# AdaLN attention with a 16-expert layer: another order of the first loads and of the first layernorm's statistics, and five late weight loads issued by ScalarE instead of SyncE

## The diff under test

1. First loads. `wmod` comes in two parts (the columns of the first layernorm, 512 of 1536, ahead of x; the rest behind). x comes in pieces of 1, 1, 2, 2, 2 batches instead of 2, 2, 2, 2. `ident` and `wqkv` are issued by ScalarE on its own queue, and raw weights 0 and 1 come after the small constants.
2. Step -2. VectorE takes the statistics of batch 0 and applies them, then reads the columns of `mod`; the statistics of batch 1 follow. GpSimd clears the padding of `probs` one step later, behind its first rotation.
3. Statistics of the other batches are taken three at a time, of batches 2 to 4 in step -1 and 5 to 7 in step 0, ahead of the rows and the head norms, and their reciprocal roots in one instruction for three.
4. Late raw weights. Experts 13 to 17 are loaded by ScalarE inside its units, three units after the split of the expert whose place they take has been started; experts 16 and 17 change places with each other. SyncE goes straight from raw weight 12 to the loads of the routed rows.
5. Some semaphores are merged.

```diff
-STAGED = {9: 17, 10: 16, 11: 15, 12: 14, 15: 17}
+STAGED = {9: 17, 10: 16, 11: 15, 12: 14, 15: 17, 16: -2, 17: -1}
...
+LOAD_AT = {HIGH_AT[BEFORE[n]] + 3: n for n in range(EARLY, NE) if BEFORE[n] in HIGH_AT}
...
-def load_raw(sp, a, w, n):
+def load_raw(eng, a, w, n):
 
     if BEFORE[n] is not None:
-        split_done(sp, w, BEFORE[n])
-    sp.dma_start(unsplit(w, n), a["w_raw"][n]).then_inc(w.raw_in[PLACE_OF[n]], 16)
+        split_done(eng, w, BEFORE[n])
+    eng.dma_start(unsplit(w, n), a["w_raw"][n]).then_inc(w.raw_in[PLACE_OF[n]], 16)
...
+        LOADS = [range(0, 1), range(1, 2), range(2, 4), range(4, 6), range(6, 8)]
+        STATS = {-1: range(2, 5), 0: range(5, 8)}
...
             sp.dma_start(ct[:], a["ct"]).then_inc(s.c_in, 16)
-            sp.dma_start(wmod, a["wmod"]).then_inc(s.wmod_in, 16)
+            sp.dma_start(wmod[:, :, 0:2 * HID], a["wmod"][:, :, 0:2 * HID]).then_inc(s.wmod_in, 16)
+            load_x(0)
...
-            load_x(0)
-            load_raw(sp, a, w, 0)
-            load_raw(sp, a, w, 1)
-            sp.dma_start(ident[:], a["ident"]).then_inc(s.w_in, 16)
-            sp.dma_start(wqkv[:], a["wqkv"]).then_inc(s.w_in, 16)
             sp.dma_start(rope[:], a["rope"]).then_inc(s.w_in, 16)
+            load_x(1)
+            sp.dma_start(wmod[:, :, 2 * HID:6 * HID], a["wmod"][:, :, 2 * HID:6 * HID]).then_inc(s.wmod_rows_in, 16)
             sp.dma_start(mask_f[:], a["mask"]).then_inc(s.w_in, 16)
             sp.dma_start(wo[:], a["wo"]).then_inc(s.wo_in, 16)
             sp.dma_start(wgate[:], a["wgate"]).then_inc(s.wo_in, 16)
+            load_x(2)
+            load_raw(sp, a, w, 0)
+            load_raw(sp, a, w, 1)
...
-            for b in range(1, B // 2):
-                load_x(b)
+            for j in range(3, len(LOADS)):
+                load_x(j)
...
 # GpSimd, step b
-                    first_rstd(0)
-                    pool.wait_ge(s.w_in, 64)
+                    first_rstd(range(0, 1))
+                    first_rstd(range(1, 2))
+                    pool.wait_ge(s.w_in, 32)
...
-                if b + 3 < B:
-                    first_rstd(b + 3)
-                if b == -2:
+                if b in STATS:
+                    first_rstd(STATS[b])
+                if b == -1:
                     pool.wait_ge(s.cols_mm, 1)
                     pool.wait_ge(s.rows_mm, 1)
                     pool.memset(probs[:, :, :, SC:PC], MASKED_P).then_inc(s.probs_set, 1)
...
 # ScalarE
+            act.dma_start(ident[:], a["ident"]).then_inc(s.id_in, 16)
+            act.dma_start(wqkv[:], a["wqkv"]).then_inc(s.wq_in, 16)
...
 # VectorE, step b
                     layernorm1_stats(0)
                     layernorm1_apply(0)
+                    columns()
                     dve.wait_ge(s.wqkvh_done, 1)
                     dve.tensor_tensor(wqkvl[:], wqkv[:], wqkvh[:].bitcast(F32), ALU.subtract).then_inc(s.wqkvl_done, 1)
                     split_h(0)
+                    layernorm1_stats(1)
+                    layernorm1_apply(1)
...
                 if lead:
                     mean_square(b + 1)
+                for n in STATS.get(b, ()):
+                    layernorm1_stats(n)
...
-                if b + 3 < B:
-                    layernorm1_stats(b + 3)
                 if lead:
                     normed_qk(b + 1)
...
-                if b + 3 < B:
+                if b >= -1 and b + 3 < B:
                     layernorm1_apply(b + 3)
...
 # TensorE, step -2, ahead of the rows of mod
+                    pe.wait_ge(s.wmod_rows_in, 16)
...
 # SyncE, expert layer
-        for n in range(EARLY + 2, 16):
-            load_raw(sp, a, w, n)
+        for n in range(EARLY + 2, NE):
+            if n not in LOAD_AT.values():
+                load_raw(sp, a, w, n)
...
         for i in range(TILES):
-            if i in (10, 11):
-                load_raw(sp, a, w, 6 + i)
...
 # ScalarE, unit u
+            if u in LOAD_AT:
+                load_raw(act, a, w, LOAD_AT[u])
```

More of the change, by code:

```diff
@@ L182, in build @@
         stage = {n: nc.alloc_sbuf_tensor_at(f"w_stage{n}", [P, RAW], F32, offset=address(nc, low) + 4 * (n - SHARED) * WE)
-                 for n in sorted(set(STAGED.values()))}
+                 for n in sorted(set(STAGED.values())) if n > 0}
         routed = nc.alloc_sbuf_tensor_at("w_routed", [P, E, WE], F32R, offset=address(nc, low))
@@ L276, in attention @@
         stats = sb("stats", [P, QT, 6])
-        mv = sb("mv", [P, QT, 2])
-        veps = sb("veps", [P, QT])
+        mv = sb("mv", [P, NT, 2])
+        veps = sb("veps", [P, NT])
         veps2 = sb("veps2", [P, QT])
         meansq = sb("meansq", [P, QT * NG])
-        rstd = sb("rstd", [P, QT])
+        rstd = sb("rstd", [P, NT])
         xhat = sb("xhat", [P, QT, HID])
@@ L334, in attention @@
         s = named({n: sem(n) for n in (
-            "c_in w_in wmod_in wo_in ct_tanh_done ct_silu_done cols_mm rows_mm cols_done rows_copied rows_neg_done "
-            "rows_sign_done rows_sign2 rows_done rows_stored x1_stored zeros_set heads_zeroed consts_set pool_consts probs_set wqkvh_done wqkvl_done woh_done wol_done "
+            "c_in id_in wq_in w_in wmod_in wmod_rows_in wo_in ct_tanh_done ct_silu_done cols_mm rows_mm cols_done rows_copied rows_gates "
+            "rows_done rows_stored written zeros_set pool_consts probs_set wqkvh_done wqkvl_done woh_done wol_done "
             "stats_done mv_done var_eps rstd_done xhat_done xhat_t ht_done hth_done htl_done qkv_mm qkv_done rcos_done rsin_done "
@@ L340, in attention @@
             "stats2_done mv2_done var2_eps rstd2_done xhat2_done scaled2_done h2_done h2_t h2t_done logits_mm gate_done").split()})
-        x_in = [sem(f"x_in{b}") for b in range(B // 2)]
+        LOADS = [range(0, 1), range(1, 2), range(2, 4), range(4, 6), range(6, 8)]
+        x_in = [sem(f"x_in{j}") for j in range(len(LOADS))]
         mod_in = [sem(f"mod_in{p}") for p in range(2)]
+        STATS = {-1: range(2, 5), 0: range(5, 8)}
         f = experts(nc, a, out, mod_rows, x1d, rows_d, y_d, hrow, ident, tab, w, r, g, sc_ps, qkv_ps, tp, pv, sem, s)
@@ L357, in _, with load_x @@
         def _(sp):
+            def load_x(j):
+                b = LOADS[j]
+                src = a["x"][b.start:b.stop].rearrange("b (t p) h -> p (b t) h", p=P)
+                sp.dma_start(x1[:, b.start * QT:b.stop * QT], src).then_inc(x_in[j], 16)
             sp.dma_start(ct[:], a["ct"]).then_inc(s.c_in, 16)
-            sp.dma_start(wmod, a["wmod"]).then_inc(s.wmod_in, 16)
-            def load_x(b):
-                src = a["x"][2 * b:2 * b + 2].rearrange("b (t p) h -> p (b t) h", p=P)
-                sp.dma_start(x1[:, 2 * b * QT:(2 * b + 2) * QT], src).then_inc(x_in[b], 16)
+            sp.dma_start(wmod[:, :, 0:2 * HID], a["wmod"][:, :, 0:2 * HID]).then_inc(s.wmod_in, 16)
+            load_x(0)
             def load_mod(b, p):
@@ L391, in store_x1 @@
                 sp.wait_ge(s.x1_done, b + 1)
-                sp.dma_start(x1d[b * QT:(b + 1) * QT].rearrange("t p h -> p t h"), x1[:, b * QT:(b + 1) * QT]).then_inc(s.x1_stored, 16)
+                sp.dma_start(x1d[b * QT:(b + 1) * QT].rearrange("t p h -> p t h"), x1[:, b * QT:(b + 1) * QT]).then_inc(s.written, 16)
             load_raw(sp, a, w, 2)
@@ L404, in _ @@
             for e in range(E):
-                sp.dma_start(rows_d[e * CAP:e * CAP + P], zeros[:]).then_inc(s.heads_zeroed, 16)
+                sp.dma_start(rows_d[e * CAP:e * CAP + P], zeros[:]).then_inc(s.written, 16)
             store_x1(B - 2)
             store_x1(B - 1)
-            sp.wait_ge(s.x1_stored, 16 * B)
-            sp.wait_ge(s.heads_zeroed, 16 * E)
+            sp.wait_ge(s.written, 16 * (B + E))
             sp.wait_ge(s.gate_done, B)
@@ L421, in first_rstd @@
             def first_rstd(b):
-                pool.wait_ge(s.var_eps, b + 1)
-                pool.tensor_tensor(rstd[:], veps[:], minus_half[:, 0:QT], ALU.pow).then_inc(s.rstd_done, 1)
+                part = slice(b.start * QT, b.stop * QT)
+                pool.wait_ge(s.var_eps, b.stop)
+                pool.tensor_tensor(rstd[:, part], veps[:, part], minus_half[:, 0:len(b) * QT], ALU.pow).then_inc(s.rstd_done, len(b))
             def rotate_sin(b):
@@ L495, in _ @@
         def _(act):
+            act.dma_start(ident[:], a["ident"]).then_inc(s.id_in, 16)
+            act.dma_start(wqkv[:], a["wqkv"]).then_inc(s.wq_in, 16)
             act.wait_ge(s.c_in, 16)
             act.activation(ct_tanh[:], ct[:], ACT.Tanh, scale=0.5).then_inc(s.ct_tanh_done, 1)
-            act.wait_ge(s.w_in, 64)
+            act.wait_ge(s.wq_in, 16)
             act.activation(wqkvh[:], wqkv[:], ACT.Copy).then_inc(s.wqkvh_done, 1)
@@ L553, in step @@
                 if b == -2:
+                    act.wait_ge(s.w_in, 32)
                     act.activation(mask[:], mask_f[:], ACT.Copy).then_inc(s.mask_set, 1)
+                    act.wait_ge(s.id_in, 16)
```

(34 more changed lines are left out.)

## The program it belongs to

```python
mod = (silu(c) @ wmod).reshape(8, 6, 1, 256)        # sa, ca, ga, sb, cb, gb
h = layernorm(x) * (1 + ca) + sa
x = x + ga * attention(h, Wq, Wk, Wv, Wo)           # RoPE, q/k/v normalised per head, capped scores
h = layernorm(x) * (1 + cb) + sb
scores = sigmoid(h @ gate_w.T) + expert_bias        # best 2 of 4 groups, then 4 of their experts
y = sum over the 4 chosen of w_e * (silu(h @ w1_e) * (h @ w3_e)) @ w2_e
z = (silu(h @ sw1) * (h @ sw3)) @ sw2               # the shared experts
x = x + gb * (y + z)                                # ga, gb held away from zero (at least 0.25)
```

## The kernel as it stood

| | before |
|---|---|
| median of 3 runs | 556.94 us |
| the profiled execution, own time | 558.7 us |
| its span | 556.4 us |
| granted TensorE clock, mean | 0.834 |
| TensorE busy | 423.6 us (76%) |
| VectorE busy | 384.3 us (69%) |
| GpSimd busy | 256.1 us (46%) |
| ScalarE busy | 244.1 us (44%) |
| 16 DMA engines, mean rate | 125 GB/s |

### One profiled run, no edit

How to read it: one execution, slowest core, us unless ns; L and a number is a source line. 1 busy time by engine, 2 the same in 40 slices (tenths; PEclk the granted TensorE clock), 3 DMA queues, 4 the chain that set the end, 5 groups by cost and what they waited for, 6 DMA issues and landing times.

```text
span 556.4 us, 10596 instructions
## 1 busy us (share of the span) xinstructions
PE 423.6 (76%) x2841; PEld 387.4 (70%) x2841; DVE 384.3 (69%) x1179; ACT 244.1 (44%) x569; POOL 256.1 (46%) x266
## 2 busy tenths in 40 slices
PE   2638887788967765295845696999999999999653
PEld 2326885767857564194835585899999999989542
DVE  1377796987977662239655385977777777756998
ACT  1347365353560501232313374666666666655210
POOL 1153460615866577305371003544444444444990
PEclk9975896977986856569776798999999999999775
DMA  8404203201130319102532514344444444438942
GB/s 306 128 2 148 81 10 138 65 29 48 55 123 24 110 42 324 64 19 83 215 126 78 153 50 167 110 142 142 142 141 140 138 141 142 144 120 277 395 161 85
DMA packets 38294, 69.68 MB, mean 125 GB/s; under 512 B 5720, under 2 KB 27864, under 8 KB 38112
## 3 DMA queue, kind: packets, MB, share of 16 engines
q1 hardware_dynamic: 31328, 49.08, 27.8%
q0 software_dynamic: 6912, 19.93, 9.7%
HBM read 42.49 MB, written 26.51 MB: 124 GB/s over the span
## 4 chain that ended last, share of the span: by engine, by line
PE 46%; DVE 22%; issue 10%; another core or an unknown queue 6%; ACT 6%; DMA 5%; POOL 4%; SPq 1%; DVEq 0%; ACTq 0%; POOLq 0%
PE sc_ps L1630 4%; PE sc_ps L1632 4%; PE sc_ps L1631 4%; PE qkv_ps L1613 3%; DVE yt L1476 2%; PE qkv_ps L904 2%; DMA y_d<-yout,to 2%; PE pv L996 2%; PE pv L995 2%; DVE yt L1479 2%; PE qkv_ps L906 2%; PE qkv_ps L905 2%; PE pv L993 2%; PE sc_ps L1652 1%
## 5 line engine op out<-in xcount | busy, mean ns | idle before, releaser
L1414 POOL DMA_INDIRECT y_d<-yout,to x80 | 81.2, 1015 | 125.4 <-ACT yout L1448 120.2
L1282 POOL DMA_INDIRECT rows_d<-hrow,slots x64 | 66.4, 1037 | 39.4 <-issue 17.0
L441 POOL TENSOR_TENSOR rn<-meansq,minus_half 128x12 f32<-128x12 f32 x16 | 36.6, 2304 | 65.2 <-DVE meansq L703 65.2
L1427 ACT ACTIVATE f_xh<-qkv_ps 128x256 fp32r<-128x256 f32 x96 | 36.9, 384 | 62.9 <-PE qkv_ps L1613 52.7
L1560 DVE SCALAR_TENSOR_TENSOR hid<-silu,xin,sc_ps 128x64 f32<-128x64 f32 (+1 forms) x160 | 47.2, 336 | 22.1 <-PE sc_ps L1641 8.0
L1630 PE MATMUL sc_ps<-w_routed,f_xh 128*128 x160 | 58.8, 367 | 0.0
L1432 ACT ACTIVATE silu<-sc_ps 128x176 f32<-128x176 f32 x112 | 35.7, 319 | 52.1 <-PE sc_ps L1632 45.3
L1538 DVE TENSOR_TENSOR f_xl<-qkv_ps,f_xh 128x256 fp32r<-128x256 f32 x96 | 40.6, 423 | 23.2 <-ACT f_xh L1427 19.0
L1632 PE MATMUL sc_ps<-w_routed,f_xh 128*128 x160 | 52.0, 325 | 0.0
L1631 PE MATMUL sc_ps<-w_routed,f_xl 128*128 x160 | 52.0, 325 | 0.0
L1613 PE MATMUL qkv_ps<-ident,xin 128*128 128x128 f32 x160 | 31.4, 278 | 10.2 <-DMA xin<-rows_d 10.2
(11 more groups left out here) (261 smaller groups left out, 1394.5 us busy)
## 6 DMA issues: line engine op xcount, KB each, us to landing
xin<-rows_d SPq DMA_DIRECT2D x80, 144.0 KB
yt<-y_d SPq DMA_DIRECT2D x16, 512.0 KB, 11.9
raw<-in_w_raw SPq DMA_DIRECT2D x13, 608.0 KB, 3.9
mod<-mod_rows SPq DMA_DIRECT2D x8, 384.0 KB
w_stage<-in_w_raw SPq DMA_DIRECT2D x5, 608.0 KB, 4.0
rows_d<-zeros SPq DMA_DIRECT2D x16, 144.0 KB
x<-in_x SPq DMA_DIRECT2D x4, 512.0 KB, 8.2
x1d<-x SPq DMA_DIRECT2D x8, 256.0 KB
```

Of the source, the lines that this page charges most:

```text
L441: pool.tensor_tensor(rn[:, part], meansq[:, part], minus_half[:, part], ALU.pow).then_inc(s.rn_done, 1)
L1282: pool.indirect_dma_start(rows_d, bass.IndirectOffsetOnAxis(ap=r.slots[:, t, k:k + 1], axis=0), hrow[:, t], None).then_inc(r.sent[t // QT] ...
L1414: pool.indirect_dma_start(y_d, bass.IndirectOffsetOnAxis(ap=to[:, i:i + 1], axis=0), yout[:, i % YR], None)\
L1427: act.activation(xh[:, j % XB], xt_ps[:], ACT.Copy).then_inc(s.xh, 1)
```

## Measured

Change in run time: -3.9%.

| | before | changed |
|---|---|---|
| median | 556.28 us (10 runs, 553.1 to 558.69) | 535.49 us (10 runs, 530.69 to 540.73) |
| the profiled execution, own time | 558.7 us | 533.72 us |
| its span | 556.4 us | 531.9 us |
| granted TensorE clock, mean | 0.834 | 0.837 |

The ratio is 0.9605 (95% interval 0.9563 to 0.9647). The medians differ by 20.8 us and the two profiled spans by 24.5 us, so these two traces overstate the change by about 4 us. The ratios in this document leave out disturbed executions, which the medians hold, so the two need not agree exactly.

The account below looks back on a forecast made before the run. The prediction took a wait to set the end at both the start and the routed tiles. Its terms, 7 + 10.2 + 2 - 1.5, gave nearly 18 us off and a forecast of 539.5 us, range 533 to 547.

Parts of the forecast that it names:

- the two places: The start, up to GpSimd's first rotation, and the beginning of the routed tiles; at both a wait sets the end.
- the start: From the load of wmod to the first rotation on GpSimd: about 7 us off in all.
- the late loads: Routed tiles, raw weights of experts 15 and 16 ahead of the rows on SyncE: 10.2 + 2 - 1.5 us.
- the split load of wmod: Start: the first part is a third of 6.69 us, but other loads share the engines; 3 us off.
- the 2 us taken off for the batched statistics: Steps -1 and 0: VectorE has more statistics there, part of it on the path; 2 us given back.
- 10.2 us of waits: Routed tiles: TensorE's waits behind the raw weights of experts 15 and 16 together, 10.2 us, go.
- 2 us of slow matmuls: Routed tiles: after such a pause matmuls take 0.29 against 0.16 us until about 320; 2 us more won.
- five issues on ScalarE: Routed tiles: issuing the five loads on ScalarE takes back about 1.5 us.
- Taking the statistics of batch 0 off the path: Start: they run while wmod loads and TensorE computes the columns; another 2 to 3 us off.
- Freeing the first rotation on GpSimd: Start: it no longer waits for the rows and the clearing; about 3.5 of 4.4 us go.
- All later steps inherit it: After the start: all later steps keep the about 7 us, since each waits for the one before.
- The way to a slower kernel: ScalarE stands at five loads, some 4 us each, and batched statistics eat the start's gain; about 560 us; slower 0.02.

Follow-up runs that it names:

- new start alone: Changed kernel with the raw weights of late experts back on SyncE at their old places; 553.44 against 550.94 us, then 553.23 against 555.93 us for the kernel before.
- late loads alone: Kernel before with part 4 only: experts 13 to 17 loaded by ScalarE, 16 and 17 exchanged; 540.71 against 550.94 us, ratio 0.9878.
- only the second wait put back: Changed kernel with only experts 13 to 15 loaded by ScalarE, 16 and 17 by SyncE as before; 545.73 us, ratio 0.978 to the kernel before.

## Looking back

### Why the forecast of 539.5 us was right, and where its terms were off

The changed kernel took 535.5 us, 4 us less than forecast and inside the range of 533 to 547. The main mechanism at each of the two places was the one forecast. Both terms of the sum were too small, the start by 1.5 us and the late loads by 2.4. That the start came out as near as that was in part luck: the split load of wmod gave half of what was counted, and the 2 us taken off for the batched statistics were not lost.

**The main cause is SyncE's order.** It issued the raw weights of late experts, which wait for VectorE's splits, ahead of the rows of the routed tiles, and TensorE stood 5.5 and 4.7 us at those rows. With these loads on ScalarE, the load of the first rows is issued 8.7 us after the last scatter of rows to `rows_d` instead of 17.3, and both waits are gone. Of the kernel before, the chain at the second wait:

```profile
339.71 0.42 DVE w_routed L239
...
341.03 3.43 DMA xin<-rows_d
...
344.50 0.69 PE qkv_ps L1613 x2
```

The place for these rows (tile 10) had been free since 332.8, when VectorE had done with tile 4, and they were issued at 341.0, behind a raw weight that left at 340.2, once the split above had ended: the order held them, and not the room. Nine traces show it side by side, in us. Some of them have only a part of the change; the last scatter of y is that of the last tile's result.

| late loads issued by | from last scatter to `rows_d` to first tile | from first tile to last scatter of y |
|---|---|---|
| SyncE: kernel before; new start alone, twice; new start alone with the statistics one batch at a time | 20.9; 21.0, 17.0; 19.2 | 185.7; 185.1, 186.3; 186.0 |
| ScalarE: changed kernel, twice; late loads alone; changed kernel with the statistics one batch at a time; changed kernel with `probs` cleared ahead of the first rotation | 14.4, 14.3; 14.6; 14.4; 15.5 | 179.3, 176.3; 177.3; 177.3; 177.6 |
| mean of the four, mean of the five | 19.5, 14.6 | 185.8, 177.6 |

The difference of the means is 4.9 + 8.2 = 13.1 us. The late loads alone measured 540.7 us against 550.9: 10.2 us by medians, and 0.7 to 12.7 by the interval of the ratio, so the 13.1 lie just above what that run shows.

**The late term was too small.** The forecast took 10.2 us of waits, 2 us of slow matmuls, and gave 1.5 us back for five issues on ScalarE: 10.7 us, against 13.1. The waits were right, 10.2 counted and 9.6 won (4.9 ahead of the first tile, 4.7 behind it). The slow matmuls were undersized: the other 3.5 us of the tiles' 8.2 are theirs. Behind a wait TensorE's matmuls take 0.29 us instead of 0.16 (1.2 instead of 2.4 GHz), and this is paid after each of the two waits. The first tiles of the kernel before, and those behind its second wait (stretch and length in us; busy us of TensorE, its weight loads, VectorE, ScalarE, GpSimd; granted clock; share of the DMA engines; GB/s):

```profile
314.50:317.00 2.50, 2.50 (x11) 2.43 (x11) 0.42 (x1) 0.43 (x2) 0.00 (x0) 0.50 0.67 185
319.00:320.50 1.50, 1.50 (x9) 1.48 (x7) 1.20 (x2) 0.54 (x2) 0.00 (x0) 0.58 0.00 0
320.50:322.00 1.50, 1.50 (x13) 1.50 (x12) 1.44 (x5) 1.46 (x3) 0.00 (x0) 1.00 0.00 0
344.50:347.00 2.50, 2.50 (x9) 2.31 (x10) 0.58 (x2) 0.66 (x2) 0.84 (x1) 0.50 0.88 316
```

TensorE was busy throughout at half the clock for some 5.8 us behind the first wait and 3 us behind the second, which is an estimate of 2.9 and 1.5 us lost; the forecast had 2 us for the first and nothing for the second. Over its first 35.5 us of tiles the kernel before had a granted clock of 0.87, the changed one 1.00. With only the second wait put back, the tiles took 8.4 us longer than in the changed kernel beside it and 7.1 us longer than the mean of the five, 5.6 of it the wait. The Trainium skill, "TensorE: Matmul & The Clock Gate", section "HAM oscillation — how this bites in real kernels", describes a matmul burst that starts slowly again after each wait for a DMA; these rows agree. The issues cost less than feared: each of the five takes 0.33 to 0.37 us, and from 282 to 340 us ScalarE shows no wait for a split at all.

**The start was near in sum and off in its parts.** It was counted at 7 us and brought the first rotation 8.5 us forward. Splitting the load of wmod was counted at 3 us and gave 1.5, with x and wqkv on their way in the same microseconds (370 GB/s from 4 to 8 us). Taking the statistics of batch 0 off the path, where they stood behind the columns of mod, was counted at 2 to 3 us and gave 3.2: the transposes moved from 14.72 to 10.03 us, and 1.5 of these 4.7 are the load. Freeing the first rotation on GpSimd of the rows of mod and the clearing of `probs` was counted at 3.5 us; the gap from the projection's end to it shrank from 4.4 to 1.2 us, so 3.2, and the projection was 0.6 us shorter. In sum 8.5 us at the first rotation. With the clearing put back ahead of the rotation alone, the rotation came at 23.3 us instead of 18.9.

**The give-back of 2 us for the batched statistics did not come.** From the first tanh of the scores to the first x1, x after attention, six traces with three batches at a time took 25.6 to 26.8 us, two with one at a time 25.5 and 25.6: at most 1.3 us lost, and four of the six took about 1 us less than those two from there to the first scatter. With statistics one at a time the changed kernel was 17.3 us below the kernel before beside it, and with three at a time 20.8 and 23.3 us below, so taking them one at a time shows no gain there either.

**"All later steps inherit it" held for the steps, and is settled for the whole time only together with the late loads.** Of the 8.5 us, 7.9 were left at the first tanh of the scores, 7.4 at the first x1, and 8.7 at the first scatter. The changed kernel came 20.8 and 23.3 us below the kernel before, near the sum of the 8.5 us of the start and the 13.1 of the late loads, 21.6 us. The parts by themselves do not add up so by their medians. The late loads alone measured 10.2 us below the kernel before; the new start alone measured 2.5 us above it and then 2.7 us below, and 8.3 us below with the statistics one batch at a time. On top of the late loads the start with the statistics one at a time was worth 7.0 us (540.7 to 533.7), and on top of the new start the late loads were worth 20.6 us (553.2 to 532.6), of which the marks around the tiles show 12.7 and attention, with the same code, 7.7. Attention, from first rotation to last scatter, took 255 to 272 us in the ten traces, and over one part of it, where two traces of the same code took 62.7 and 67.3 us, their granted clock was 0.84 and 0.76. Whether the new start with the late loads on SyncE makes low clocks likelier, or four to six executions happened to show them, stays open.

**The way to a slower kernel did not occur.** The forecast's strongest one had ScalarE standing some 4 us at each of its five loads, for VectorE's splits. The three units between a split's start and the load that follows it were enough: in each of the five traces with all five loads on ScalarE it shows no wait for a split.

### What to carry to other kernels

A load that must wait for its place belongs on a queue whose later loads nobody is short of: look in the chain for a transfer of data that was ready long before, and then for what its issuing engine stood at. Price such a wait with the slow matmuls behind it as well, here 5.6 us of wait and 7 to 8 us of time. And where a long stretch varies by several microseconds from execution to execution, price a change of a few microseconds by the times between marks in several traces rather than by medians of a few runs.

### What was not expected of the hardware

The weights wqkv came forward a great deal, although the DMA engines moved no more bytes: ScalarE's copy of them began at 4.92 us instead of 14.21, while both kernels moved 6.05 MB in the first 20 us, and the rate from 8 to 12 us was 392 GB/s after and 411 before. What changed is what lay ahead. On SyncE the load had been issued at 3.98 us, behind `wmod`, two batches of x, two raw weights and `ident`, and landed 9.3 us later; on ScalarE it was issued at 1.17 us and landed 3.7 us later. The copy had also waited for one semaphore of four loads and now waits for wqkv alone. No run separates the queue from this order. The Trainium skill, "DMA: Bandwidth & Descriptors", section "Issuing engines are not separate DMA queues", states that transfers of all issuing engines run on the same 16 engines and interleave; the rates agree with it.

GpSimd's roots of three batches in one instruction (six numbers for each partition) took 3.31 us in step -1 and 1.32 us in step 0; roots of one batch (two numbers) took 0.70 to 1.00 us each in the kernel before. The two instructions together, 4.6 us, saved nothing to speak of against six of about 0.78 us, 4.7 us, and the first stands in the changed kernel's chain ahead of the next layernorm:

```profile
31.87 3.28 POOL rstd L431
35.15 0.03 issue
35.20 0.05 issue
35.25 1.04 DVE xhat L685 x2
```
